# Gated cross-attention block with a 4-bit feed-forward: gate and up products with the weight blocks stationary

### What is the reference?

```python
x = x + tanh(g_xattn) * attention(key=ctx, value=ctx, query=layernorm(x))   # softmax over keys, 128 x 128
# feed-forward: HID 512, INTER 1376, 4-bit weights in int32 words
Wg, Wu, Wd = dequant(...)      # W[k,n] = scales[g_idx[k],n] * (w4[k,n] - (z4[g_idx[k],n] + 1)); 4 (gate, up) or 10 (down) groups
xf = layernorm(x)
h = silu(xf @ Wg) * (xf @ Wu)  # 128 x 1376
out = x + tanh(g_ffn) * (h @ Wd)
```

### Which lines change?

The gate and up products take 128x128 blocks of the weights as the stationary operand and x2T (128 columns) as the moving one, so that their results stand turned, hidden columns on partitions. `turn_hidden`, ScalarE's copies behind it and the separate last block go. Chunk 0 is stored with 384 columns, the spare ones cleared. The row factor now runs along the free dimension: a matmul with the identity spreads it over a 128x128 tile (`rstd_row`), VectorE multiplies the gate by it, ScalarE takes Silu, and the factor of up, with tanh(g_ffn), goes in at the output. The group sums come out on 8 partitions and are spread to 128 partitions by a matmul with a 0-1 matrix. A load of the Silu table stands ahead of `copy_scales(0)`.

```diff
-                width = WIDTH[c] + (SUMS if (c, gu) == (0, 0) else 0)
-                mm = pe.matmul(psum[:, acc_bank[c][gu], 0:width], x2T[:, t, :], w_gu[c][gu][:, t, 0:width], start=(t == 0), stop=(t == KT - 1),
-                               skip_group_check=True)
+                for b in range(STORED[c] // P):
+                    mm = pe.matmul(psum[:, acc_bank[c][gu], b * P:(b + 1) * P], w_gu[c][gu][:, t, b * P:(b + 1) * P], x2T[:, t, :],
+                                   start=(t == b == 0), stop=(t == KT - 1), skip_group_check=True)
...
+            def zeros_part(c):
+
+                for b in range(STORED[c] // P):
+                    many = min(P, WIDTH[c] - b * P)
+                    for gu in range(2):
+                        rows = slice(ROWS * gu, ROWS * gu + ROWS) if c == 1 else slice(2 * ROWS + ROWS * gu, 3 * ROWS + ROWS * gu)
+                        mm = pe.matmul(psum[0:many, acc_bank[c][gu], b * P:(b + 1) * P], zero_table[rows, 1 if c == 0 else 0, b * P:b * P + many],
+                                       high_half(sum_left[:, 2, :])[rows, :], start=False, stop=True, tile_position=(rows.start, 0), skip_group_check=True)
+                return mm
...
-            def turn_hidden(c):
-
-                pe.wait_ge(hidden_made, c + 1)
-                for t in range(DOWN_TILES[c]):
-                    mm = pe.transpose(turn_ps[c][:, t * P:(t + 1) * P], hidden[:, FIRST_DOWN[c] + t, :], ident[:, :])
-                mm.then_inc(hidden_turned, 1)
...
             gather_group(3)
-            for gu in range(2):
-                zeros_part(0, gu).then_inc(projected, 1)
+            zeros_part(0).then_inc(projected, 2)
+            pe.wait_ge(pool_ln2, 3)
+            pe.matmul(rstd_ps, rstd2_neg.broadcast_to([P, P]), ident[:, :], start=True, stop=True).then_inc(rstd_spread, 1)
             project(10)
             project(11)
+            pe.wait_ge(rstd_copied, 1)
             project(12)
...
-            pe.transpose(turned_sums_ps, sums_wide[:, :, :, :, :].rearrange("p c m r g -> p (c m r g)"), ident[:, :]).then_inc(sums_turned, 1)
+            pe.matmul(turned_sums_ps, spread_rows[sum_rows, :], group_sums[sum_rows, :], start=True, stop=True,
+                      tile_position=(SPARE, 0)).then_inc(sums_turned, 1)
...
+            def scale_gate(c):
+
+                dve.wait_ge(projected, 2 * c + 1)
+                dve.wait_ge(rstd_copied, 1)
+                blocks = STORED[c] // P
+                dve.tensor_tensor(scaled[:, c % 2, 0:STORED[c]].rearrange("p (b m) -> p b m", b=blocks),
+                                  psum[:, acc_bank[c][0], 0:STORED[c]].rearrange("p (b m) -> p b m", b=blocks),
+                                  rstd_row[:, :].unsqueeze(1).broadcast_to([P, blocks, P]), ALU.mult).then_inc(gate_scaled, 1)
...
+                dve.tensor_tensor(hiddenT[:, :, :].rearrange("p t n -> p (t n)")[:, FIRST_DOWN[c] * P:FIRST_DOWN[c] * P + STORED[c]],
+                                  gated[:, c % 2, 0:STORED[c]], psum[:, acc_bank[c][1], 0:STORED[c]], ALU.mult).then_inc(hidden_made, 1)
...
+            def gate(c):
+                act.wait_ge(gate_scaled, c + 1)
                 if c >= 2:
-                    act.wait_ge(gated_made, c - 1)
-                act.activation(tanh_g[:, c % 2, 0:WIDTH[c]], psum[:, acc_bank[c][0], 0:WIDTH[c]], ACT.Tanh, scale=tanh_scale).then_inc(tanh_made, 1)
...
+                    act.wait_ge(hidden_made, c - 1)
+                act.activation(gated[:, c % 2, 0:STORED[c]], scaled[:, c % 2, 0:STORED[c]], ACT.Silu).then_inc(gated_made, 1)
...
+            act.activation(table_probe[:, :], half_pow, ACT.Silu).then_inc(second_table, 1)
             copy_scales(0)
...
             copy_scales(2)
-            gate_tanh(0)
+            act.wait_ge(rstd_spread, 1)
+            act.activation(rstd_row[:, :], rstd_ps, ACT.Copy).then_inc(rstd_copied, 1)
+            gate(0)
             copy_scales(3)
-            gate_tanh(1)
+            gate(1)
             centre_words(3)
-            copy_hidden(0)
             copy_scales(4)
...
-                dve.tensor_tensor(y[:, lo:lo + P], down_ps[1][:, quarter * P:(quarter + 1) * P], x2[:, lo:lo + P], ALU.add).then_inc(y_made, 1)
+                dve.scalar_tensor_tensor(out=y[:, lo:lo + P], in0=down_ps[1][:, quarter * P:(quarter + 1) * P], scalar=h_scale, in1=x2[:, lo:lo + P],
+                                         op0=ALU.mult, op1=ALU.add).then_inc(y_made, 1)
```

More of the change, by code:

```diff
@@ L74 @@
 SUMS = 2 * GI
+PADDED = -(-SHORT // P) * P
+STORED = [PADDED] + [D] * 2
 WARM_UP = 14
@@ L141, in build_program @@
         down_words = sb("down_words", [P, 4, D], I32)
-        w_gu = [[sb(f"w{c}{gu}", [P, KT, WIDTH[c] + (SUMS if (c, gu) == (0, 0) else 0)], F32) for gu in range(2)] for c in range(3)]
+        w_gu = [[sb(f"w{c}{gu}", [P, KT, STORED[c]], F32) for gu in range(2)] for c in range(3)]
         w_down = sb("w_down", [P, DT, DOWN_COLS], F32)
@@ L146, in build_program @@
         ident_b = sb("ident_b", [P, P], BF16)
+        spread_rows = sb("spread_rows", [P, P], F32)
         index = sb("index", [P, 3, N_IDX], F32)
@@ L163, in build_program @@
         table_probe = sb("table_probe", [P, 1], F32)
-        sums_wide = sb("sums_wide", [P, 2, 2, PACK, GI], F32)
+        group_sums = sb("group_sums", [P, P], F32)
+        rstd_row = sb("rstd_row", [P, P], F32)
         sum_left = sb("sum_left", [P, 3, P], F32)
-        tanh_g = sb("tanh_g", [P, 2, D], F32)
+        scaled = sb("scaled", [P, 2, D], F32)
         gated = sb("gated", [P, 2, D], F32)
-        hidden = sb("hidden", [P, DT, P], F32)
         hiddenT = sb("hiddenT", [P, DT, P], F32)
-        last_hiddenT = sb("last_hiddenT", [P, P], F32)
+        down_sums = sb("down_sums", [P, P], F32)
         y = sb("y", [P, D], F32)
-        half_pow, veps1, score_scale, exp_bias, exp_sum, exp_inv, veps2, rstd2, tanh_scale, h_scale, tanh_half, ctx_mean, mean2 = (small[:, n:n + 1] for n in range(13))
+        half_pow, veps1, score_scale, exp_bias, exp_sum, exp_inv, veps2, rstd2, rstd2_neg, h_scale, ctx_mean, mean2 = (small[:, n:n + 1] for n in range(12))
         psum = stack.enter_context(nc.psum_tensor("psum", [P, 8, D], F32))
@@ L187, in build_program @@
         turned_sums_ps = psum[:, 1, HALF:HALF + P]
-        turn_ps = [psum[:, 0], psum[:, 1], psum[:, 2]]
+        rstd_ps = psum[:, 3, 0:P]
         last_turn_ps = psum[:, 0, 0:P]
@@ L218, in build_program @@
         short_cols, long_cols = slice(LONG_COLS, GU_COLS), slice(0, LONG_COLS)
-        (first_table, x_loaded, ctx_loaded, tables_loaded, zeros_loaded, down_loaded, stored) = (sem(n) for n in (
-            "first_table", "x_loaded", "ctx_loaded", "tables_loaded", "zeros_loaded", "down_loaded", "stored"))
+        (first_table, second_table, x_loaded, ctx_loaded, tables_loaded, zeros_loaded, down_loaded, stored) = (sem(n) for n in (
+            "first_table", "second_table", "x_loaded", "ctx_loaded", "tables_loaded", "zeros_loaded", "down_loaded", "stored"))
         first_words_loaded = [sem("gate_words_loaded"), sem("up_words_loaded")]
@@ L239, in build_program @@
              "probs_made", "valued", "x2_made", "mean2_made", "x2T_made", "x2T_copied", "tanhs_made"))
[L240 to L243, removed]
+        (summed, sums_copied, sums_turned, sums_split, projected, gated_made, hidden_made, down_sums_cleared, gate_scaled,
+         rstd_spread, rstd_copied, pad_cleared, spread_rows_made, down_summed, down_sums_copied, last_turned, last_copied, down_done, first_half_made, y_made) = (sem(n) for n in (
+             "summed", "sums_copied", "sums_turned", "sums_split", "projected", "gated_made", "hidden_made", "down_sums_cleared",
+             "gate_scaled", "rstd_spread", "rstd_copied", "pad_cleared", "spread_rows_made", "down_summed", "down_sums_copied", "last_turned", "last_copied", "down_done", "first_half_made", "y_made"))
         block = stack.enter_context(nc.Block())
@@ L295, in _ @@
             pool.wait_ge(rows_cleared, 1)
-            pool.memset(hidden[:, 2, SPARE:P], 0.0).then_inc(hidden_cleared, 1)
+            pool.memset(down_sums[:, :], 0.0).then_inc(down_sums_cleared, 1)
+            pool.memset(w_gu[0][0][:, :, SHORT + SUMS:PADDED], 0.0).then_inc(pad_cleared, 1)
+            pool.memset(w_gu[0][1][:, :, SHORT:PADDED], 0.0).then_inc(pad_cleared, 1)
             pool.wait_ge(moments_made, 1)
@@ L318, in _ @@
             pool.tensor_tensor(down_rows(2), four_times(left, GD), four_times(high_half(left), GD), ALU.subtract).then_inc(down_scales_placed, 1)
-            pool.wait_ge(tanhs_made, 1)
-            pool.tensor_scalar(tanh_half, tanhs[:, 1:2], 0.5, 0.0, ALU.mult, ALU.add).then_inc(tanh_halved, 1)
+            for copy in range(2):
+                pool.tensor_copy(spread_rows[:, HALF // 4 * copy:HALF // 4 * (copy + 1)].rearrange("p (m r g) -> p m r g", m=2, g=GI),
+                                 ident[:, SPARE:SPARE + SUMS].rearrange("p (m g) -> p m g", m=2).unsqueeze(2)
```

(101 more changed lines are left out.)

### Where does the old version spend its time?

The page is one execution under the profiler, slowest core; times in us unless marked ns, Lnnn a source line. Parts: engine busy times, 40 slices in busy tenths (PEclk is TensorE's granted clock), DMA queues, the critical chain, the costliest instruction groups (busy, mean ns, idle before and its releaser), DMA issues.

```text
span 51.7 us, 1004 instructions; the slowest of 8 cores (50.9 to 51.7 us)
## 1 busy us (share of the span) xinstructions
PE 46.2 (89%) x242; PEld 28.5 (55%) x242; DVE 34.9 (67%) x76; ACT 22.3 (43%) x46; POOL 20.5 (40%) x50
## 2 busy tenths in 40 slices
PE   1999757999999999999999999999999999999600
PEld 1669646694584655142452553352477888888300
DVE  0005377899993899598999999993698997210510
ACT  0918925434629399273590617196530003002000
POOL 3798589900278916867002971008090000000000
PEclk9999999999999999999999999999999999999999
DMA  0393789899930100000000000000000000000041
GB/s 0 49 360 91 200 160 245 269 355 288 329 136 40 30 0 0 0 6 0 0 0 0 0 0 0 0 0 0 13 0 0 0 0 0 0 0 0 0 155 48
DMA packets 1753, 3.59 MB, mean 69 GB/s; under 512 B 202, under 2 KB 1098, under 8 KB 1620
## 3 DMA queue, kind: packets, MB, share of 16 engines
q1 hardware_dynamic: 1604, 3.46, 22.8%
q10 hardware_dynamic: 144, 0.07, 0.4%
HBM read 3.27 MB, written 0.26 MB: 68 GB/s over the span
## 4 chain that ended last, share of the span: by engine, by line
PE 76%; DMA 9%; DVE 4%; issue 2%; SPq 2%; DVEq 1%
PE psum L724 39%; PE psum L745 18%; DMA table_words<-tables_in 9%; PE psum L694 4%; PE psum L683 2%; PE psum L739 2%; PE psum L710 2%; PE psum L790 2%; PE psum L690 2%; DVE hot_gu L385 1%; PE psum L732 1%; PE psum L810 1%; SPq L250 1%; PE psum L826 1%; DVE y L557 1%
## 5 line engine op out<-in xcount | busy, mean ns | idle before, releaser
L724 PE MATMUL psum<-w,x2T 128*128 128x512 f32 (+2 forms) x48 | 21.5, 568 | 0.0
L724 PEld LDWEIGHTS psum<-w,x2T 128*128 128x128 f32 x48 | 8.0, 189 | 6.4 <-issue 5.7
L419 DVE SCALAR_TENSOR_TENSOR w<-words,psum 128x512 f32<-128x512 uint8 (+1 forms) x19 | 11.0, 621 | 0.8 <-PE psum L694 0.6
L745 PE MATMUL psum<-w_down,hiddenT 128*128 128x266 f32 (+1 forms) x40 | 9.5, 386 | 0.0
L745 PEld LDWEIGHTS psum<-w_down,hiddenT 128*128 128x128 f32 x40 | 7.3, 190 | 1.8 <-issue 0.7
L427 DVE SCALAR_TENSOR_TENSOR w_down<-down_words,psum 128x512 f32<-128x512 uint8 (+1 forms) x9 | 5.7, 683 | 1.4 <-PE psum L690 1.3
L276 POOL TENSOR_TENSOR w<-pool_words,pool_scales 128x512 f32<-128x512 bf16 (+1 forms) x5 | 5.5, 1100 | 2.0 <-ACT pool_scales L580 1.6
L580 ACT ACTIVATE pool_scales<-psum 128x512 f32<-128x512 f32 (+1 forms) x7 | 4.0, 572 | 5.3 <-PE psum L694 4.2
L363 DVE BATCH_NORM_STATS2 stats<-x 128x6 f32<-128x512 f32 x2 | 1.4, 694 | 5.5 <-DMA x<-x_in 4.5
L279 POOL TENSOR_TENSOR w_down<-pool_words,pool_scales 128x512 f32<-128x512 bf16 x2 | 2.3, 1166 | 5.2 <-ACT pool_scales L580 5.2
L675 PE MATMUL psum<-const-bfloat16-1.0 128*128 128x256 bf16 x14 | 3.1, 414 | 1.1 <-PEq L101 1.1
(11 more groups left out here) (120 smaller groups left out, 62.6 us busy)
## 6 DMA issues: line engine op xcount, KB each, us to landing
words<-words_in SPq DMA_DIRECT2D x2, 512.0 KB, 6.1
down_words<-down_in SPq DMA_DIRECT2D x1, 1024.0 KB, 10.6
words<-words_in SPq DMA_DIRECT2D x2, 176.0 KB, 2.6
ctx<-ctx_in SPq DMA_DIRECT2D x1, 256.0 KB, 2.7
x<-x_in SPq DMA_DIRECT2D x1, 256.0 KB, 2.9
table_words<-tables_in SPq DMA_DIRECT2D x1, 130.5 KB, 4.5
out<-y SPq DMA_DIRECT2D x1, 128.0 KB, 1.8
zq<-zeros_in SPq DMA_DIRECT2D x1, 88.0 KB, 3.8
```

The lines of the kernel that those rows point to most:

```text
L419: dve.scalar_tensor_tensor(out=w_gu[c][gu][:, t, 0:WIDTH[c]], in0=byte(words[c][:, gu, :], t), scalar=-CENTRE, in1=gather_bank(n)[:, 0:WID ...
L724: mm = pe.matmul(psum[:, acc_bank[c][gu], 0:width], x2T[:, t, :], w_gu[c][gu][:, t, 0:width], start=(t == 0), stop=(t == KT - 1), skip_gro ...
L745: return pe.matmul(down_ps[half][:, 0:width], hiddenT[:, i, :] if stationary is None else stationary, w_down[:, i, at:at + width], start=( ...
```

### How long did it take before?

| what | value |
|---|---|
| time, two runs | 53.16 and 54.47 us (median 53.82) |
| profiled execution | 53.25 us, its slowest core's span 51.7 us |
| TensorE matmul busy | 46.2 us (89%), 242 records; granted clock 0.991 to 1.000 on all cores |
| VectorE, ScalarE, GpSimd busy | 34.9, 22.3, 20.5 us |
| chain: gate and up products (L724) | 39% of the span |
| chain: down products (L745) | 18% |
| chain: turns of hidden (L739) | 0.33 + 0.44 + 0.44 us |
| chain: zero products (L732) | 0.15 + 0.21 + 0.22 us |
| windows 24 to 32 and 32 to 40 us | TensorE busy 8.00 of 8.00 us in each |
| TensorE's waits | L675 1.1, L683 0.6, L778 0.4, L767 0.3 us; none after 10 us |
| gathers of the first down group (L690) | on TensorE at 32.73 us |

### What did the forecast say?

It took TensorE to bound the stretch the change acts in. Queue terms summed to -0.15 us; with two waits, +0.75 us on a base near 53.4 us gave 54.1 us, range 53.0 to 55.6 us.

### Faster or slower?

Slower: a run takes 2.6% more time than it did.

The changed kernel took 54.76 us (median of 11 runs, 54.33 to 56.08) against 53.21 us before (10 runs, 52.99 to 54.47). The ratio is 1.026, 95% interval 1.022 to 1.031, or 1.4 us. The medians lie 1.55 us apart because they also hold runs in which the cores of one die were slower whatever the kernel, and which every ratio here leaves out. The profiled execution took 54.81 us, its slowest core's span 53.2 us (before 51.7). The granted TensorE clock was 0.993 to 1.0 on all cores.

A forecast was written before the change was run, and what follows sets the result against it.

The forecast's parts named there:

- its three cases: Whole kernel's time: faster by over 2% at chance 0.12, within 2% at 0.53, slower by over 2% at 0.35.
- Products cost about the same, plus 0.4 us for padding: Gate and up products on TensorE: four records 0.44 us, as one 512-column record before; padding chunk 0 to 384 columns, +0.4 us.
- the feared 0.125 us: Strongest way to a clear loss: 176 back-to-back records at 0.125 us each, weight loads less hidden, adding 2.5 us.
- Eleven turns off the queue, -1.2 us: TensorE's queue loses 11 turns of hidden blocks, 0.33 us for three, saving 1.2 us.
- the premise that TensorE alone bounds this stretch: TensorE, busy 8.00 of 8.00 us from 24 to 40 us: queue gains or losses go straight into the time.
- Zero products +0.35 us: On TensorE, 22 small zero matmuls (0.7 to 1.2 us) replace six (0.6 us): +0.35 us.
- Group sums by a two-pass product, +0.1 us: On TensorE, the sums come by a two-pass product instead of one turn: +0.1 us.
- Row factor's spread +0.2 us, and its wait +0.3: TensorE's two-pass spread, +0.2 us; behind the first zero products at about 22.1 us it awaits GpSimd's 22.44 us step, +0.3 us.
- Second gate +0.6 us: ScalarE's second gate waits for VectorE's scaling, delaying GpSimd's words, picks and down table that TensorE wants by 32 to 32.7 us.

### Why the prediction held, and which of its terms were off

The prediction was 54.1 us with a range of 53.0 to 55.6, as a small loss whose likeliest case lay within 2%. The kernel took 54.76 us, 2.6% slower than the 53.21 us before. Direction and range held. The size was half of the real one: its sum was +0.75 us, and measured were 1.4 us by the ratio and 1.55 by the medians. The likeliest of its three cases was the wrong one.

**The main cause.** The change trades the turns of hidden for dearer products at nearly no net profit, and the row factor's new path, with the new group sums, then costs more than is left. Each half was measured alone in the kernel before. Leaving out the turns gave back 0.95 us (52.26 us), and turning only the products cost 0.8 us (54.00 us): together about -0.15 us, where the whole change cost +1.4. If the halves add, which no run tested, about 1.5 us lie in the rest of the change. Its largest measured part is one wait. VectorE must scale the gate before ScalarE's Silu, and ScalarE's queue stood still 3.10 us for the second one. GpSimd's weight tiles 19 and 23, whose words ScalarE prepares, came late, tile 23 fell on VectorE's unpacking of the down words, and the four unpackings took 2.75 us in place of 1.91, so that TensorE waited ahead of the second down gathers (38.09 us). With the second Silu moved behind those words and scales in ScalarE's queue and nothing else changed, the kernel took 54.11 us: 1.0% of the 2.6% came back, and that stretch of TensorE's queue, from the fourth gathers to the second down gathers, shrank from 15.70 to 15.09 us.

**Products cost about the same, plus 0.4 us for padding: too small.** This is the step that failed most. Turned alone they cost 0.8 us in time and 0.97 us in TensorE's queue. The new record was read rightly: one of 128 columns starts every 0.11 us with its 192 ns weight load hidden, four in 0.447 us, and none of the feared 0.125 us was seen. The old one was read too dear. Its 0.44 us was a fourth of the 1.77 us that the chain gave for a group, and that holds the gap at the edge of the group too. Inside a group a record of 512 columns starts every 0.43 us. The same two jobs, behind the first turns, in the kernel before and with only the products turned:

```profile
26.44 1.88 PE L724 MATMUL psum<-w,x2T 128*128 128x512 f32 x4
26.99 1.95 PE L729 MATMUL psum<-x2T,w 128*128 128x128 f32 x16
```

Less the last record (595 and 275 ns) that is 0.43 us for each of three steps, and 0.112 us for each of fifteen. So the 32 long records lose 0.5 us in all where the forecast had nothing, and the 16 of the short chunk 0.57 us where it had 0.4 (three records of 128 columns take 0.335 us, one of 360 or 352 columns took 0.30). The gap beside a group is no cost of the change: the first record behind bf16 gathers lasts about 0.1 us longer in both kernels (697 ns against 592, now 377 against 275).

**Eleven turns off the queue, -1.2 us: the hold was right, the worth 0.95 us.** Without them alone, 0.2 us came back as a wait ahead of the second down gathers. VectorE's weights for them were ready 0.84 us ahead in the kernel before and 0.36 us ahead without the turns; in the changed kernel, where TensorE does wait for them, it was 0.51 us. So VectorE was close behind already in the kernel before, and the premise that TensorE alone bounds this stretch held only for small gains.

**Zero products +0.35 us: wrong.** The 22 small ones cost within 0.1 us what the six large ones did (0.23 us for eight against 0.22 us for two in the last chunk). Gate and up lie on different rows of the array and their records start 1 to 3 ns apart, and from one such pair to the next it was 54 to 57 ns.

**Group sums by a two-pass product, +0.1 us: near.** The two records held 0.42 us up to the next turns, where the single turn held 0.23 us with only the products turned.

**Row factor's spread +0.2 us, and its wait +0.3: shown, but not worth as much.** The two records hold 0.23 us and the wait was 0.31 us. With the spread one product later the wait was gone and the time was 54.82 us, no better: the stretch is closed by VectorE and GpSimd, who gave the gain back. With the second Silu moved as well, the queue won 0.2 us more and the time was 54.02 us against 54.11, which can't be told from no change. How much of the 0.31 us counts, between 0 and 0.2, stays open.

**Second gate +0.6 us: right in size, right in that ScalarE blocks, wrong in place and in what carries the cost.** The forecast had ScalarE blocked until about 30 us and TensorE waiting for tile 19, the picks and the down table by 32 to 32.7 us. They came just in time (sixteen records in 2.00 us, unstretched). The cost arose 5 us later, by GpSimd's late product lengthening VectorE's unpacking. With GpSimd's tile 23 held back until the unpacking was done, and ScalarE as late as ever, the four unpackings took 1.91 us, TensorE's wait was gone and its stretch took 15.11 us in the trace; in the time this kernel (54.65 us, 1.019 to 1.032) can't be told from the changed one or from the one with the second Silu moved. That the size agrees is in part luck, as the forecast did not have this path. The sum as a whole had luck too: the products' term was about 0.6 us too low by the queue, and the zero products' 0.3 us too high hid half of it.

**What stays.** With both waits treated the kernel still took 54.02 us, 0.8 us over the kernel before. In TensorE's queue it loses 0.94 us ahead of the fourth gathers: 0.49 in the products, 0.19 more for the group sums than the single turn held, and some 0.2 us in two gaps of unknown cause, ahead of the group sums and ahead of those gathers. In the middle stretch it gains nothing (14.87 us against 14.83), since the larger products (0.44 us) and the spread of the row factor (0.23 us) eat what two of the three sets of turns gave. Behind it 0.4 us are gained by the third set.

### What carries over to other kernels?

When an operand is turned to save transposes, price the three things apart: the transposes (what they hold, less what the next engine in line lets through), the products by the distance from one record to the next inside a group on both sides, and the new place of the per-row factor. The last was the dear one here, since it put one engine in front of another in the middle of a fixed queue. Look at every item behind the new wait in that queue and ask who else is fed by it, and what the late work will run beside. A wait that the profile shows need not be worth its length: here VectorE and GpSimd closed the stretch, and 0.31 us of visible wait taken away gave 0 us.

### What did the runs show of the hardware that was not expected?

VectorE's unpacking (shift and mask, int32, SBUF to SBUF) and GpSimd's two-input product took turns in these traces. An unpacking that began well inside a running product ended 0.29 us after the product: in the changed kernel at 34.69 us, begun at 33.30, beside a product ending at 34.40, and in the kernel before 0.95 us in place of 0.54, ending 0.29 us after GpSimd's product. The first of the four, begun at 32.84 us, only 0.25 us before tile 19's product ended, took its usual 0.54 us, and that also ended 0.29 us after the product. The lines of the kernel before:

```profile
19.89 1.16 POOL L276 TENSOR_TENSOR w<-pool_words,pool_scales 128x512 f32<-128x512 bf16 x1 [1.64 <-ACT pool_scales L580]
```

```profile
20.39 0.95 DVE L404 TENSOR_SCALAR words<-words,table_words 128x512 int32<-128x512 int32 x1
```

The Trainium skill, page "SBUF — State Buffer", section "SBUF: two separate sides", calls the pair of ports that VectorE and GpSimd share an "exclusive lock", held for a whole instruction, for which VectorE's two-port modes compete. The traces agree: 1386 ns against 536 for the same instruction, and GpSimd's product beside it, itself begun at 33.05 us while the first unpacking still ran, took 1.35 us in place of 1.16. VectorE's weight products, which read PSUM, weren't touched: three took 1.88 us with GpSimd's product at 37.01 us beside them, as elsewhere.

The f32 weight load of 192 ns was fully hidden under matmul records of 128 columns: 24 records in 2.84 to 2.94 us, one per 0.11 us, although that distance is shorter than the load. The Trainium skill, page "TensorE: Matmul & The Clock Gate", section "Architectural detail: the array is 16× 32×32, not 1× 128×128", says of the queue that it "can pull LDWEIGHTS ahead of in-flight MATMULs"; a start every 0.11 us with loads of 192 ns agrees with it.

The load of ScalarE's Silu table hardly shows. It took 1.28 us, but ScalarE stood idle 1.14 us in that place before, its next copy began 0.4 us later (13.76 against 13.37 us), and TensorE's waits name nothing behind it. No run left it out:

```profile
12.36 1.28 ACT L636 ACT_TABLE_LOAD   x1
```
